# Graph attention on one core: where the second collecting stage holds its sums, its weights and its row of numbers

**Trace summary.** One profiled execution on the slowest core, in us unless ns is written; L12 is line 12 of the kernel. 1 busy time (PEld: TensorE's weight loads), 2 busy tenths in 40 slices (PEclk: granted clock), 3 DMA queues, 4 the chain that ended last, 5 costly groups with the idle time before them and its releaser, 6 DMA issues. The chain is left out here.

```text
span 2183.3 us, 31354 instructions
## 1 busy us (share of the span) xinstructions
PE 1835.2 (84%) x7461; PEld 1388.1 (64%) x7462; DVE 1929.5 (88%) x2388; ACT 553.6 (25%) x1348; POOL 1445.3 (66%) x1428
## 2 busy tenths in 40 slices
PE   6769999988389999997799999984988887779997
PEld 5656666666267777775566666652766655567776
DVE  7759999999699999995799999996999988878994
ACT  3223333333321111111333333323111111132222
POOL 3067777777577777771677777775777777566553
PEclk9989999998699999999799999986999999989999
DMA  8588888888678888883888888885777777641111
GB/s 287 181 278 292 284 284 286 278 283 271 195 216 264 256 261 263 262 258 127 256 280 280 288 278 286 275 271 162 211 210 210 210 210 210 194 144 59 58 49 47
DMA packets 194708, 492.03 MB, mean 225 GB/s; under 512 B 36556, under 2 KB 57932, under 8 KB 194647
## 3 DMA queue, kind: packets, MB, share of 16 engines
q0 software_dynamic: 106624, 349.00, 52.0%
q1 hardware_dynamic: 85142, 137.07, 18.2%
q10 hardware_dynamic: 2880, 5.24, 0.8%
HBM read 431.21 MB, written 59.66 MB: 225 GB/s over the span
## 5 line engine op out<-in xcount | busy, mean ns | idle before, releaser
L845 POOL DMA_INDIRECT all_work<-k_rows,all_work x664 | 630.2, 949 | 226.3 <-issue 188.5
L845 POOL DMA_INDIRECT v_ring<-v_rows,coll_index x632 | 614.5, 972 | 215.4 <-issue 196.6
L1489 PE MATMUL coll_banks<-coll_ev,coll_hot 128*128 128x260 f32 x2656 | 646.2, 391 | 96.9 <-DVE all_work L1599 50.9
L1489 PEld LDWEIGHTS coll_banks<-coll_ev,coll_hot 128*128 128x128 f32 x2656 | 491.5, 191 | 232.2 <-DVE coll_ev L1585 120.8
L1048 PE MATMUL score_q_ps<-score_q,score_hot 128*128 x1328 | 394.1, 421 | 84.8 <-DVE score_q L1088 54.6
L1076 DVE TENSOR_TENSOR all_work<-score_q_ps,all_work 128x1024 f32<-128x1024 f32 x332 | 404.6, 1220 | 44.0 <-PE score_q_ps L1048 18.1
L1585 DVE TENSOR_TENSOR coll_ev<-v_ring,coll_banks 128x1024 f32<-128x1024 f32 x332 | 402.0, 1211 | 27.1 <-DMA v_ring<-v_rows,coll_index 21.4
L1081 DVE TENSOR_REDUCE graph_edge<-all_work 128x1024 f32 (+1 forms) x332 | 397.9, 1209 | 0.0
L1048 PEld LDWEIGHTS score_q_ps<-score_q,score_hot 128*128 128x128 f32 x1328 | 257.8, 200 | 178.7 <-issue 126.6
L1157 ACT ACTIVATE score_hot<-score_local,all_iota_col 128x512 fp32r<-128x512 uint8 x166 | 120.0, 723 | 588.5 <-DVE all_work L1076 556.5
L1599 DVE TENSOR_TENSOR all_work<-all_work,coll_banks 128x520 f32 x354 | 243.7, 688 | 13.1 <-PE coll_banks L1489 9.6
(11 more groups left out here) (310 smaller groups left out, 2242.0 us busy)
## 6 DMA issues: line engine op xcount, KB each, us to landing
score_xt<-x_turned SPq DMA_DIRECT2D x42, 512.0 KB, 6.4
all_work<-k_rows,all_work POOLq DMA_INDIRECT x664, 4.8
score_local<-local_dst SPq DMA_DIRECT2D x166, 64.0 KB, 4.6
x_turned<-keys_xt SPq DMA_DIRECT2D x20, 512.0 KB, 4.4
score_skip<-in_x SPq DMA_DIRECT2D x40, 256.0 KB, 4.8
v_rows<-score_v_out SPq DMA_DIRECT2D x40, 256.0 KB
skip_rows<-score_skip SPq DMA_DIRECT2D x40, 256.0 KB, 3.8
x_turned<-coll_xt SPq DMA_DIRECT2D x20, 512.0 KB, 4.6
```

The source lines that it names most:

```text
L845: nc.gpsimd.indirect_dma_start(rows[:, slot, t, :], None, table, at).then_inc(arrived[slot], 16)
L1489: last = nc.tensor.matmul(sums[sum_slots[u]][:, part, :], m, ev[:, s % EVS, t, part * AGG // 2:(part + 1) * AGG // 2], start=s == 0 or t = ...
```

**Timings so far.**

| what | value |
|---|---|
| time, median of 3 runs | 2185.71 us (2184.21 to 2185.98) |
| time of the profiled execution | 2185.17 us |
| its span | 2183.3 us |
| PE busy | 1835.2 us (84%) |
| DVE busy | 1929.5 us (88%) |
| ACT busy | 553.6 us (25%) |
| POOL busy | 1445.3 us (66%) |
| second collecting stage, first weighing to last addition | 1520.82 to 1904.51 us in the span |
| first gather of that stage after the ring was full | starts at 1522.84 us |
| last gather of that stage | starts at 1896.66 us |

**Reference program.**

```python
q = (x @ Wq[l] + bq[l]).reshape(N, H, D)
k = (x @ Wk[l] + bk[l]).reshape(N, H, D)
v = (x @ Wv[l] + bv[l]).reshape(N, H, D)
a = (q[dst] * k[src]).sum(-1) * scale
amax = jax.ops.segment_max(a, dst, num_segments=N)
e = jnp.exp(a - amax[dst])
denom = jax.ops.segment_sum(e, dst, num_segments=N)
alpha = e / (denom[dst] + 1e-16)
agg = jax.ops.segment_sum(alpha[:, :, None] * v[src], dst, num_segments=N).reshape(N, C)
x = agg + (x @ Ws[l] + bs[l]) + enc
```

**Patch.** In the second layer's collecting stage there are four pairs of PSUM banks for the sums instead of three, taken in turns of 4, 4, 3, 3, 3 over the 17 uses of a loop body. The banks for this come from moving `e` (now `e_held`, a tile in SBUF) and the row of numbers (now read from `k.iota_row` in SBUF) out of PSUM. VectorE weighs six steps ahead of the addition instead of two, and `ev` has eight slots instead of four. The early tables `fresh` and `fwd` are laid elsewhere in SBUF. The first layer's stage keeps its two pairs, its PSUM copies, two steps and four slots.

```diff
-EVS = 4
+EV_SLOTS, WEIGH_AHEAD = (4, 8), (2, 6)
+SUM_TURNS = ((2,) * 8 + (1,), (4, 4, 3, 3, 3))
...
+        EVS, AHEAD = EV_SLOTS[layer], WEIGH_AHEAD[layer]
...
+        if not more:
+            e_held = ph.sb("e_held", [P, 2, HALF * TPS, HEADS])
...
-        n_sums = 2 if more else 3
+        n_sums = max(SUM_TURNS[layer])
         sums = [banks[:, 2 * i:2 * i + 2, 0:AGG // 2] for i in range(n_sums)]
-        sum_slots = [u % n_sums for u in range(USES)]
+        sum_slots = [slot for turn in SUM_TURNS[layer] for slot in range(turn)]
...
-        e_ps = banks[:, 7, 0:2 * HALF * TPS * HEADS].rearrange("p (u t h) -> p u t h", u=2, h=HEADS)
-        iota_ps = banks[:, 7, 512 - P:512]
+        if more:
+            e_at = banks[:, 7, 0:2 * HALF * TPS * HEADS].rearrange("p (u t h) -> p u t h", u=2, h=HEADS)
+            iota = banks[:, 7, 512 - P:512]
+        else:
+            e_at, iota = e_held[:], k.iota_row[:]
...
-                    nc.vector.tensor_tensor(hot[:, slot], iota_ps.unsqueeze(1).to_broadcast([P, n, P]),
+                    nc.vector.tensor_tensor(hot[:, slot], iota.unsqueeze(1).to_broadcast([P, n, P]),
...
-                    nc.vector.tensor_copy(e_ps[:, u], e_now[:, u]).then_inc(e_placed, 1)
+                    nc.vector.tensor_copy(e_at[:, u], e_now[:, u]).then_inc(e_placed, 1)
...
                         rows[:, s % V_RING].rearrange("p t (h d) -> p t h d", d=D),
-                        e_ps[:, s // HALF, s % HALF * TPS:(s % HALF + 1) * TPS, :].unsqueeze(3).to_broadcast([P, TPS, HEADS, D]),
+                        e_at[:, s // HALF, s % HALF * TPS:(s % HALF + 1) * TPS, :].unsqueeze(3).to_broadcast([P, TPS, HEADS, D]),
...
-                weigh(0, 0, 1, 0)
-                weigh(1, 1, 1, 0)
+                for n in range(AHEAD):
+                    weigh(n, n, 1, 0)
...
-                        if not (last and s >= n_steps - 2):
-                            weigh(n + 2, (s + 2) % BODY, it + (s + 2) // V_RING + 1, 2 * it + (s + 2) // HALF)
+                        if not (last and s >= n_steps - AHEAD):
+                            weigh(n + AHEAD, (s + AHEAD) % BODY, it + (s + AHEAD) // V_RING + 1, 2 * it + (s + AHEAD) // HALF)
...
-                        if at == 5 and not last:
+                        if at == HALF - AHEAD - 1 and not last:
                             place_e(2 * it + h + 1, 1 - h)
...
-                        act.wait_ge(summed, USES * it + (s + EVS - 2 if s >= EVS else s + EVS - 3))
+                        act.wait_ge(summed, USES * it + (s + 2 if s >= EVS else s + 1))
...
                             wait_from(act, e_placed, half)
+                            if EVS > HALF // 2:
+                                act.wait_ge(ev_act, USES * it + (USES + uses_before(h)))
```

More of the change, by code:

```diff
@@ L1216, in soften_collect @@
             others = [early.enter_context(nc.sbuf_tensor(f"coll{layer}_others{i}", [P, SLOTS], BF16)) for i in range(2)]
+            if not more:
+                fresh, fwd = (early.enter_context(nc.sbuf_tensor(f"coll{layer}_{n}", [P, w], dt))
+                              for n, w, dt in (("fresh", SLOTS + 2, BF16), ("fwd", SLOTS, F32)))
+        EVS, AHEAD = EV_SLOTS[layer], WEIGH_AHEAD[layer]
+        assert BODY % EVS == 0 and AHEAD < EVS
         hot = ph.sb("hot", [P, HOTS, HOT_STEPS * TPS, P])
@@ L1219, in soften_collect @@
         e_now = ph.sb("e_now", [P, 2, HALF * TPS, HEADS])
-        assert HOTS * HOT_STEPS * TPS * P + EVS * TPS * AGG + 2 * HALF * TPS * HEADS >= 2 * SLOTS
+        if not more:
+            e_held = ph.sb("e_held", [P, 2, HALF * TPS, HEADS])
+        assert HOTS * HOT_STEPS * TPS * P + EVS * TPS * AGG + 2 * HALF * TPS * HEADS >= (2 if more else 3) * SLOTS + 1
         local_now = ph.sb("local_now", [P, TILES])
@@ L1227, in soften_collect @@
         with ExitStack() as early:
-            fresh, fwd, bwd = (early.enter_context(nc.sbuf_tensor(f"coll{layer}_{n}", [P, w], dt))
-                               for n, w, dt in (("fresh", SLOTS + 2, BF16), ("fwd", SLOTS, F32), ("bwd", SLOTS, F32)))
+            if more:
+                fresh, fwd = (early.enter_context(nc.sbuf_tensor(f"coll{layer}_{n}", [P, w], dt))
+                              for n, w, dt in (("fresh", SLOTS + 2, BF16), ("fwd", SLOTS, F32)))
+            bwd = early.enter_context(nc.sbuf_tensor(f"coll{layer}_bwd", [P, SLOTS], F32))
         if more:
@@ L1246, in soften_collect @@
         big, small, cols = flat_banks[:, 0:6 * 512], banks[:, 6, 0:2 * P], banks[:, 6, 2 * P:2 * P + 2]
-        n_sums = 2 if more else 3
+        n_sums = max(SUM_TURNS[layer])
         sums = [banks[:, 2 * i:2 * i + 2, 0:AGG // 2] for i in range(n_sums)]
-        sum_slots = [u % n_sums for u in range(USES)]
+        sum_slots = [slot for turn in SUM_TURNS[layer] for slot in range(turn)]
+        assert len(sum_slots) == USES
         def uses_since(u):
@@ L1635, in _ @@
                     dve.sem_inc(lo_ready, 1)
-                link(v.tensor_copy(iota_ps, k.iota_row[:]))
+                if more:
+                    link(v.tensor_copy(iota, k.iota_row[:]))
                 one_hot(0, 0)
```

**Forecast.** The prediction took GpSimd's gathers, one per 1.25 us, to bound the second collecting stage. The fourth pair and longer lead gave 0 to -2 us, the move to SBUF half of 90 us: 2186 + 44 = about 2230 us, within 2199 to 2275.

**Outcome.** The kernel now needs 3.5% more time.

The change made the kernel slower: 2261.92 us (median of 8 runs, 2260.42 to 2263.91) against 2185.76 us for the kernel before, a ratio of 1.0349 (95% interval 1.0338 to 1.036), or 76 us. The span of the profiled execution grew from 2183.3 to 2260.3 us, by 77.0 us.

A forecast was written before the change was run, and what follows sets the result against it.

The forecast's parts named there:

- GpSimd bounds the stage: Second collecting stage: 240 gathers in 300 us, one per 1.25 us; a step takes 2.5 us, VectorE needs 2.24 us.
- a fourth pair and a longer lead win nothing: Second collecting stage: fourth pair of banks and weighing six steps ahead remove waits that don't set the end, 0 to -2 us.
- the longer lead costs nothing: Second collecting stage: weighing six steps ahead, given 0 to -2 us together with the fourth pair of banks.
- both inputs in SBUF hold a gather off: Second collecting stage: gathers starting inside weighing or one-hot are stretched once both inputs lie in SBUF; 44 us added.
- a multiplication with a broadcast operand: Strongest way to the other side, second collecting stage: such multiplications don't hold gathers off, time stays 2185 us; no chance given.
- 90 us for gathers that meet VectorE at random: Second collecting stage: random meetings make gathers wait 1.1 us per cycle, 90 us over 83 cycles.
- The halving: Second collecting stage: held gathers fall into step with VectorE and additions stay free, so half of 90 us is taken, 44 us.
- the length of one instruction counts, by its square: Second collecting stage: random wait from squared instruction lengths, (2 x 1.215^2 + 0.682^2)/2 = 1.7 us per cycle, for each gather.

**Why the prediction was right in its direction and short in its size.**

**The main cause.** In the second collecting stage GpSimd's gathers set the pace: 300 of them after the ring was full, one per 1.25 us, so 2.5 us a step, which was already more than VectorE needed. With e in SBUF, weighing reads both of its inputs from SBUF, and a gather that starts inside such an instruction does not go on until it ends. 142 of the 300 gathers were stretched so, by 68 us in sum; with nothing but e and the row of numbers moved to SBUF the kernel took 2253.7 us instead of 2185.1, with e alone moved 2252.2 us, and with the longer lead alone 2197.3 us, its gathers at 948 ns. The rest of the loss of 76 us came from the longer lead, at the end of the stage.

**That GpSimd bounds the stage, and that a fourth pair and a longer lead win nothing: right for the lead, not tested for the pair alone.** With the lead alone the gathers took 375 us from first to last, as the 374 us before. The fourth pair was measured only together with the rest.

**That the longer lead costs nothing (0 to -2 us was given): wrong.** Six steps of lead instead of two cost 12 us alone, of which 9 us lie at the end of the stage. In VectorE's order the addition of a step now stands behind the weighing six steps later, which waits for rows to land. TensorE runs ahead of the additions only as far as there are pairs, so it waits for additions (72.6 us idle for them in 300 us, 17.7 before). When the last rows are weighed, five steps of products are still owed instead of one, 11.9 us of work, and nothing is left to hide them. The stage's end grew from 8.4 us to 17.5 us with the lead alone and to 19.0 us in the kernel after, where the first of these products ran at a granted clock of 0.50. The prediction asked what waits the lead would remove, and not what work it would leave for the end.

**That both inputs in SBUF hold a gather off: right, also for a multiplication with a broadcast operand.** Of the 300 gathers of the kernel after, 141 were longer than 1.05 us, and each of them ended 0.81 to 0.83 us after a weighing did. With only the row of numbers in SBUF there were 14 such gathers, and each ended 0.81 to 0.83 us after a one-hot. The additions, with one input in PSUM and one in SBUF, held up none: in the kernel before, 113 of the 300 gathers started inside one, and none took more than 0.96 us. Nor does the copy of e explain the loss, although it now goes from SBUF to SBUF: it is made once in eight steps and takes 0.25 us, and only two gathers beyond 0.96 us are not explained by a weighing; they took 1.00 and 1.01 us.

The rule behind this stands in the Trainium skill, "SBUF — State Buffer", "Who interferes with whom": a VectorE instruction with two SBUF inputs contends with a GpSimd instruction that reads SBUF, while one with at most one SBUF input, outside the 2-port performance modes, does not. The traces agree on both halves: gathers whose list of rows lies in SBUF took 1163 ns on average beside weighings of the first kind and 946 ns beside those of the second. The same section reports that a `tensor_tensor` had not stalled DMA in an earlier probe; for these indirect gathers the measurement decides, and it says that it does. Whether it is the reading of the list that waits was not measured by itself.

**The size: short.** The prediction worked out 90 us for gathers that meet VectorE at random, and halved it, because a held gather falls into step with VectorE. It did fall into step, but into a bad one: once the ring was empty, a weighing started when its rows had landed (in 117 of the last 118 steps 2.5 to 2.9 us after the end of the second gather's instruction on GpSimd), so it stood at nearly the same place in GpSimd's rhythm each time. 123 of the 142 stretched gathers started 0.45 to 0.85 us into a weighing; nearly one of every two gathers met one and waited about 0.5 us (3.0 us for two gathers instead of 2.5). That gave 68 us, and with 10 us at the end a loss of 76 us where 44 was forecast. The range of 2199 to 2275 us held the 2262 us. The halving was the mis-sized term: 44 us was put for what measured 68.

**That the length of one instruction counts, by its square: the direction is borne out, the square is not.** The 90 us added up the squares of the lengths, as gathers that meet VectorE at random would give. With weighing cut into two instructions of 0.69 us the stretched time fell from 67.1 to 32.2 us (2216.3 us instead of 2253.7), although VectorE read two inputs from SBUF for longer; the squares of 0.69 and 1.23 us, with the one-hot's, would leave some 46 us (an estimate). The one-hot alone, also 0.68 us long but made once in two steps, stretched the gathers by 4.1 us, where the squares give 10 us beside the 67.7 us of weighing alone (an estimate too). As gathers and weighings keep step with each other, the place at which they meet counts as well as the length.

**What to carry to other kernels.**

Where a chain of gathers issued by GpSimd sets the time, keep one input of each long VectorE instruction beside it in PSUM; before moving an operand out of PSUM to win banks, look in the trace for gathers that are already stretched beyond their usual time, and see which VectorE instruction ends just before they do. If both inputs must lie in SBUF, shorter instructions hold the gathers less. And a longer lead of one stage over the next wins nothing where the source of both is the bound, while it leaves its length as work behind the last arrival.

**What the runs showed of the hardware.**

A gather that starts inside a VectorE instruction with both inputs in SBUF waits for its end. What decides is where the gather starts. In the kernel after, 142 of the 300 gathers started more than 0.03 us after a weighing had started and more than 0.14 us before it ended, and all 142 were stretched, to end 0.81 to 0.83 us after it. Of the other 158 none took more than 1.01 us, though a weighing began while 153 of them were running, in some cases 0.01 us after their start. As an unhindered gather takes 0.946 us, a held one seems to have about 0.13 us of it behind it (an estimate from these two durations).

VectorE barely pays for its part: weighing took 1226 ns instead of 1215. And cutting VectorE's weighing in two, which cost it 155 ns a step (1382 instead of 1227 ns), made the kernel 37 us faster than the same kernel with whole weighings, measured on two chips on which the kernel before differs by less than 1 us.
